# First cross attention of a decoder, written anew: maxima over two banks, half key tiles in three banks, a reciprocal by log and exponent

## The edit

`stage_attention` is no longer called for this stage; a new function `stage_long` takes its place, for this stage alone. The arithmetic, the split into bf16 and the transfers stay; the steps are written out, without a loop.

- *Maxima.* A slot now holds the same query half and key quarter of two heads, one above the other in the array, in two neighbouring banks (0 and 1, or 2 and 3). VectorE takes both maxima in one instruction over 2 x 401 columns. There are 16 slots in a step, and they form one stream that runs 16 to 19 slots ahead of the tiles (`issued`). Before the first shift TensorE issues 18 of them.
- *Half tiles.* A key tile's transposed scores are two units of 512 columns, one for each half of the array. Units, shifts and denominators take banks 4, 5 and 7 in turn (`ring`, `place`); a unit waits until the one three places before has been read. ScalarE takes the exponents half by half; `ac_prob` holds three tiles.
- *Reciprocal.* The spread denominators get their own place in the ring, behind the second tile of the next step. ScalarE inverts them as exp(-log) (lines 1159 and 1161); VectorE's copy and reciprocals are gone.

```diff
+    def issued(n):
+        return min(NS * SLOTS, SLOTS + (n + EARLY) * SLOTS // KT)
+    ring = [("shift", 0, 0)]
+    for s in range(NS):
+        for t in range(KT):
+            ring += [("part", s * KT + t, h) for h in range(2)]
+            if t == 1 and s > 0:
+                ring.append(("spread", s - 1, 0))
+            if t == KT - 2 and s + 1 < NS:
+                ring.append(("shift", s + 1, 0))
+    ring.append(("spread", NS - 1, 0))
...
+                def plain_scores(i):
...
+                    if i > 1:
+                        pe.wait_ge(scores_read.s, scores_read.at(i - 1))
+                    for h in range(2):
+                        r = slice(64 * h, 64 * h + KR)
+                        ins = pe.matmul(k.ps[:, i % 2 * 2 + h, 0:401], qz[r, s % NBUF, gg, qt * P:(qt + 1) * P],
+                                        kb[r, s % NBUF, gg, c * 400:c * 400 + 401], start=True, stop=True)
+                    ins.then_inc(scores.s, 1)
...
+                def transposed_scores(n):
...
+                    for h in range(2):
+                        free(("part", n, h))
+                    for gg in range(2):
+                        for h in range(2):
+                            r = slice(64 * h, 64 * h + KR)
+                            ins = pe.matmul(k.ps[0:rows, bank(("part", n, h)), gg * N:(gg + 1) * N],
+                                            kb[r, s % NBUF, gg, t * P:t * P + rows], qb[r, s % NBUF, gg, :],
+                                            start=True, stop=True)
+                            if gg == 1:
+                                ins.then_inc(st_ready.s, 1)
...
+                for n in range(NS * KT):
+                    s, t = divmod(n, KT)
+                    transposed_scores(n)
+                    if t == 1 and s > 0:
+                        denominators(s - 1)
+                    if t == KT - 2 and s + 1 < NS:
+                        shift_rows(s + 1)
+                    while done < issued(n):
+                        plain_scores(done)
+                        done += 1
+                    if n > 0:
+                        weigh(n - 1)
...
+                        v.tensor_reduce(mxp[:, qt * G + 2 * gg:qt * G + 2 * gg + 2, c:c + 1],
+                                        k.ps[:, i % 2 * 2:i % 2 * 2 + 2, 0:401], AX.X, ALU.max).then_inc(scores_read.s, 1)
...
+                def invert(s):
+                    a.wait_ge(spread_t.s, spread_t.at(s + 1))
+                    a.activation(lg[:, s % 2, :], k.ps[:, bank(("spread", s, 0)), 0:N], ACT.Ln).then_inc(logged.s, 1)
+                    a.wait_ge(logged.s, logged.at(s + 1))
+                    a.activation(inv[:, s % 2, :], lg[:, s % 2, :], ACT.Exp, scale=-1.0).then_inc(inverted.s, 1)
...
-                stage_attention(nc, k, "ac", T_CTX, 8 ** -0.5, None, qc, kc, vc, oc)
+                stage_long(nc, k, "ac", 8 ** -0.5, qc, kc, vc, oc)
```

176 lines of the change are left out of this document (added).

## What the kernel has to compute

```python
def _L0_xattn_ref(x, cross_input, Wk, bk, ..., Wcq, bcq, Wcv, bcv, Wp, bp):
    ...
    qc = _heads(x @ Wcq + bcq)
    kc = _heads(cross_input @ Wck + bck)
    vc = _heads(cross_input @ Wcv + bcv)
    attc = jnp.einsum('bhqd,bhkd->bhqk', qc, kc) * scale
    y = y + jnp.einsum('bhqk,bhkd->bhqd', jax.nn.softmax(attc, axis=-1), vc)
```

## Where the time went without the edit

| | us |
|---|---|
| median of 3 runs | 2521.16 (2520.04 to 2528.01) |
| the profiled execution | 2533.43 |
| its span, first to last instruction | 2531.6 |

### One profiled run, no edit

How to read it: one execution, slowest core, us unless ns; L and a number is a source line. 1 busy time by engine, 2 the same in 40 slices (tenths; PEclk the granted TensorE clock), 3 DMA queues, 4 the chain that set the end, 5 groups by cost and what they waited for, 6 DMA issues and landing times. The chain is left out here.

```text
span 2531.6 us, 45399 instructions
## 1 busy us (share of the span) xinstructions
PE 1952.1 (77%) x17125; PEld 1062.2 (42%) x17125; DVE 1258.9 (50%) x2694; ACT 945.4 (37%) x1346; POOL 379.4 (15%) x312
## 2 busy tenths in 40 slices
PE   2862466888898728987898487438999999998498
PEld 1541243232233414653456255323555445554365
DVE  2752267787878233336633377254444444452322
ACT  1530143265656432220254134122444444444133
POOL 2110112000000000004543034101111011100100
PEclk8985578588879859998999667655999999999699
DMA  5417923132221001101000100011211121110010
GB/s 175 112 36 212 295 56 80 29 79 60 71 70 48 14 0 50 37 12 55 1 2 1 34 1 2 25 29 46 47 45 34 38 47 45 34 36 2 17 34 25
DMA packets 170755, 128.82 MB, mean 51 GB/s; under 512 B 22036, under 2 KB 156380, under 8 KB 169948
## 3 DMA queue, kind: packets, MB, share of 16 engines
q1 hardware_dynamic: 170588, 126.50, 18.6%
HBM read 64.94 MB, written 38.68 MB: 41 GB/s over the span
## 5 line engine op out<-in xcount | busy, mean ns | idle before, releaser
L1800 DVE TENSOR_REDUCE ta_mxp<-ps 128x1 f32<-128x401 f32 x512 | 267.1, 570 | 313.6 <-PE ps L1725 313.6
L784 DVE TENSOR_REDUCE ac_mxp<-ps 128x1 f32<-128x401 f32 x512 | 273.6, 567 | 58.3 <-PE ps L631 50.4
L856 ACT ACTIVATE ac_prob<-ps 128x1024 f32<-128x1024 f32 (+1 forms) x208 | 210.0, 1023 | 116.1 <-PE ps L667 114.1
L1822 ACT ACTIVATE ta_prob<-ps 128x2048 f32<-128x2048 f32 (+1 forms) x112 | 196.5, 1755 | 147.4 <-PE ps L1761 147.4
L631 PE MATMUL ps<-ac_kb,ac_qz 50*128 50x401 bf16 x512 | 185.7, 397 | 39.6 <-DVE ac_mxp L784 19.7
L699 PE MATMUL ps<-ac_prob,ac_vs 128*32 128x256 f32 (+1 forms) x1664 | 153.7, 444 | 4.2 <-ACT ac_prob L856 4.1
L1725 PE MATMUL ps<-ta_kb,ta_qb 96*128 96x401 bf16 x512 | 138.5, 354 | 17.8 <-DMA ta_kb<-ta_kh 12.1
L1757 PE MATMUL ps<-qxf,ta_k 32*128 32x256 f32 (+1 forms) x1664 | 133.6, 405 | 10.7 <-ACT ta_shiftT L1840 9.2
L631 PEld LDWEIGHTS ps<-ac_kb,ac_qz 50*128 50x128 bf16 x512 | 48.4, 97 | 207.4 <-DVE ac_mxp L784 175.9
L1777 PE MATMUL ps<-ta_prob,ta_vs 128*32 128x256 f32 (+1 forms) x1664 | 131.5, 388 | 0.0
L1777 PE MATMUL ps<-ta_prob,ones 128*32 128x256 f32 (+1 forms) x1664 | 128.4, 380 | 0.0
(11 more groups left out here) (317 smaller groups left out, 3556.7 us busy)
## 6 DMA issues: line engine op xcount, KB each, us to landing
ta_kb<-ta_kh SPq DMA_DIRECT2D x128, 100.1 KB, 2.2
vc<-c_vt SPq DMA_DIRECT2D x48, 256.0 KB
ac_vs<-vc SPq DMA_DIRECT2D x16, 768.0 KB
ac_kb<-kc SPq DMA_DIRECT2D x32, 200.1 KB, 3.6
ta_kb<-ta_kl SPq DMA_DIRECT2D x64, 100.1 KB, 2.2
v<-p_vt SPq DMA_DIRECT2D x16, 256.0 KB
a_vs<-v SPq DMA_DIRECT2D x32, 128.0 KB
e_wi<-in_e_in SPq DMA_DIRECT2D x8, 512.0 KB, 3.6
```

The lines of the kernel that those rows point to most:

```text
L784: v.tensor_reduce(o, i, AX.X, ALU.max).then_inc(scores_read.s, 1)
L856: a.activation(prob[0:rows, ring, 0:n], banks[0:rows, 0:n], ACT.Exp, scale=scale).then_inc(exp_done.s, 1)
L1800: v.tensor_reduce(mxp[:, qt * G + g, c:c + 1], k.ps[:, turns.bank(slot), 0:401], AX.X, ALU.max).then_inc(scores_read.s, 1)
L1822: a.activation(prob[0:rows, n % 2, :, 0:w], k.ps[0:rows, 2:6, 0:w], ACT.Exp, scale=scale).then_inc(exp_done.s, 1)
```

## A guess before measuring

VectorE led, holding TensorE's queue; after the change hand-overs decide. Start and first step to 468.3, tail 25.3 and 14 steps of 21.5 end the stage at 794.6, 62.8 us less: 2521.2 - 62.8 = 2458 us, range 2425 to 2500.

## Measured

Change in run time: -2.7%.

| | before | changed |
|---|---|---|
| median (four runs each) | 2520.6 us | 2463.2 us (2431.5 to 2467.3) |
| profiled execution | 2533.4 | 2461.2 |
| stage, first score to last product | 425.2 | 353.3 |
| the program after the stage | 1674.2 | 1674.0 |

The ratio is 0.973 (95% interval 0.966 to 0.980): faster. The forecast was 2458, range 2425 to 2500. Of the 72.2 us between the two profiled executions the stage holds 71.9; nothing behind it moved.

What follows compares the result with a forecast made beforehand.

Steps and rivals of the forecast that it cites:

- The sum: Whole program: the stage ends at 794.6 against 857.4, 62.8 us less, so 2521.2 - 62.8 = 2458 us.
- the tail: End of the stage, after the last of the 14 steps: sixteenth group's tiles, sums and closing work, 25.3 us.
- The offset of 12.3: Profiled execution of before stands 12.3 us over the median of the runs; assumed to stay after the change.
- A step: One of the stage's 16 head groups: 19.65 us at full clock, 21.5 with clock falls, against 25.0 before.
- The clock: TensorE's 1.5 us wait at the shift lowers its clock in nearly each step, costing about 1.85 a step.
- The first rival: ScalarE's queue bridges the shift and TensorE's clock stays at 1.00: 92.7 us less, 2428; chance 0.18.
- The rule of the Trainium skill: TensorE cycling through PSUM banks with brief idling can swing between clock levels; would lead towards 2559.
- VectorE leads, TensorE's in-order queue is held by it: Bound of the stage before: VectorE busy 20.0 of a 23 us step, to become 16.7.
- My walk: One step followed through the queues: ScalarE's 17.3 us, 1.05 idle at the shift, 1.3 at two-pair tiles.
- Dear two-bank reads or issue stalls: Maxima at 1.13 us make VectorE lead again, 2487; or four stalls in written-out code, 2475; chance 0.18.
- Half clock most of the time: TensorE mostly at half clock makes a step 28.7 us, the stage 38 us longer, 2559; chance 0.09.
- The gain eaten: Three single banks bring each tile's scores 0.5 us late: a step of 26, time unchanged at 2521; chance 0.05.

Runs made afterwards that it cites:

- run 2: Changed kernel, with TensorE's shift wait kept but filled by eight matmuls whose result is overwritten: 2427.8 us, 0.962 of before.
- run 11: Run 5's kernel with the scores on two banks in place of four, as before the change: 2513.7 us, 0.993 of before.
- run 8: Kernel before the change, with six overwritten matmuls filling TensorE's wait at every shift but the first: 2542.0 us, 1.005 of before.
- run 10: Run 1's kernel, but a half tile's bank counts as free only when both halves are exponentiated: 2496.2 us, 0.987 of before.
- run 1: Changed kernel with EARLY raised from 3 to 5, so the maxima run two tiles further ahead of the shift: 2417.2 us, 0.957 of before.
- run 5: Run 1's kernel with each pair of scores read by two one-bank maxima instead of one two-bank read: 2419.9 us, 0.958 of before.
- run 9: Run 6's kernel with VectorE's copy of the denominators moved later and the four reciprocals placed singly between maxima: 2437.7 us, 0.964 of before.
- run 6: Run 1's kernel with the reciprocal back on VectorE, in one go ahead of the fifth maximum: 2495.0 us, 0.987 of before.

## Looking back

### Why the prediction was right, and where it was not

**The sum.** It put the stage's end at 794.6; it came at 785.1. By its terms: first exponent 450.1 for 451.7 (sixteen queued maxima take 14.5, not 16.0), the first step another 2.9 shorter, fourteen steps 295.0 for 301.0, the tail 1.1 longer. Together 9.5 too long. The offset of 12.3 that I let stay did not stay: the changed kernel's profiled execution lies 2.0 under its median, which is 14.3 the other way in all. 2458.4 less 9.5 plus 14.3 is 2463.2: part of the closeness is luck, two errors that cancel.

**A step** was to be 19.65 at full clock and 1.85 for the clock; measured were 18.78 and 2.29. ScalarE idles 0.86 at the shift (forecast 1.05) and 1.22 at four of the tiles (1.3 at three); what is left of the step is 16.7, not 17.3. VectorE is busy 15.8, not 16.7.

**The clock.** Right in mechanism for the changed kernel: run 2 fills the wait and gets 1.00 throughout. Wrong in that it falls in nearly each step: it does in nine of fourteen. The row that I read it from was the wrong one, too: the wait of 1.36 at 652.77 has a step at 1.00 behind it, the line of before shown under run 11; behind eight of the eleven shift waits that before meets at full clock it does fall, but run 8 shows that filling them doesn't keep it up. The first rival, the clock holds, at 2428, is what run 2 measures (2427.8), by luck: the rival's stage ends at 764.7, run 2's at 752.6, and the offset makes up the 12. One of the four runs of the changed kernel itself took 2431.5 at a mean granted clock of 0.860 for the program against 0.839 to 0.841 in the others and 0.857 to 0.860 in run 2, so the clock probably held in it; that run widens the interval. The rule of the Trainium skill that I weighed ("TensorE: Matmul & The Clock Gate", section "A second HAM failure mode: psum-queue depth-cycling") is borne out as far as the clock does swing with brief idling here. Run 10 marks its limit: TensorE idles 0.52 us on the mean in most tiles (69 waits between 560 and 700 us, the longest 1.2) while it cycles through three banks, and 12 of its 14 steps stand at 1.00.

**What bounds the kernel** is the step that failed. I read "VectorE leads, TensorE's in-order queue is held by it", and put first that its 20.0 us become 16.7. Taken back one at a time, the two-bank read is worth 0.16 to 0.28 a step and the reciprocal 1.2. Both at once no run took back; by runs 1, 5 and 9 VectorE would then be busy 18.2 us, an estimate, which is more than run 1's step of 17.75, so some of the relief is needed. But the banks are worth more. With the scores on two banks (run 11) each score waits for the maximum of the score two before it, with everything behind it in TensorE's queue, and a step at full clock takes 4.3 more than on four. The four are to be had because a tile lives in three banks instead of four, and freeing each half by itself is worth 4.4 (run 10). The two prices overlap and don't add: from 22.50 in before to 17.75 in run 1 there are only 4.75. Of the weight loads' waits for maxima, 9.9 us in the step of before shown above, 5.4 stand in run 11's step and 1.0 in run 5's: about half of them come back with the two banks. That VectorE's longer work makes the other half is likely but not shown, since no run changed the banks or the reads in the kernel before. My walk counted the banks and the halves as they stood in the code and so came near the right step without seeing that they carry it.

**The other rivals.** Dear two-bank reads or issue stalls: the reads take 0.991 on the mean, and no issue stall in the steps is over 0.8. Half clock most of the time: the fourteen steps average 0.85. The gain eaten: its mechanism, the late half tile, is real and costs 0.56 a tile in run 10 against the 0.5 it was priced at, though with EARLY 5 the time is then 2496 and not 2521; in the changed kernel the cover holds.

The changed kernel with EARLY 5 beats both kernels: 0.957 against 0.973.

### What to carry to other kernels

When a fast reader seems to hold TensorE, count the banks between them before making the reader faster: the trace names the reader as the releaser in both cases, and an edit that changes the banks alone tells them apart. An edit to an in-order queue has a place as well as a price; run 6 lost 58 us more than run 9 with the same work. And a wait of TensorE that costs 1 us in the chain may cost two more in clock: move its cause forward, or fill it.

### What the runs showed of the hardware

Maxima that are queued overlap: two-bank ones of 0.991 come every 0.906, one-bank ones of 0.567 every 0.485 with four banks and 0.59 with two (18.80 us for 32 in run 11). So 802 columns in one read over two banks cost 0.06 less than in two reads of one, and no more than the slope said. In the changed kernel's trace the clock falls, from 567.5 on, in a fixed rhythm of three steps, after two of three equal waits of 1.54 us; why not after the third isn't settled.
